# One wide select for three in units 9 to 15, a third leaf on ScalarE, and another order of the leaves

### Which function is being tuned?

```python
x = x + tanh(g_xattn[0]) * (fake_quant(layernorm(x)) @ fake_quant(ctx))      # K = N = 2048
h = layernorm(x)
# w_l: every weight is one of 16 values of its output row, picked by 4 bits
idx = b0 | b1 << 1 | b2 << 2 | b3 << 3                                       # from qweight's planes
w_l = take_along_axis(lut4, idx, axis=1)                                     # (2048, 2048)
w_h = take_along_axis(lut8, idx8, axis=1)                                    # for tokens with norm(x) > 64
y = where(norm(h) > 64, h @ w_h.T, h @ w_l.T) + bias                         # kernel computes w_l
x = x + tanh(g_ffn[0]) * y
```

### What does the change do?

Units 10 to 15 use another order, in which leaves 3, 5 and 7 are all freed by the fourth select count, and ScalarE makes leaves 0, 3 and 5 in that order (before: 3, then 0), GpSimd 1, 7, 2, 6 and 4. From unit 9 on the three selects by bit 1 of the leaf pairs (2, 3), (4, 5) and (6, 7) are one instruction over a strided view, which waits for all six leaves and counts for three. Unit 9 has the wide select with the old order and the old shares.

```diff
+WIDE = 9
+BEHIND_WIDE = ((0, 0), (1, 1), (3, 4), (5, 4), (7, 4), (2, 5), (6, 6), (4, 7))
+def leaf_order(n):
+    return BEHIND_WIDE if n > WIDE else ONE_BY_ONE      # ONE_BY_ONE is the old LEAF_ORDER
 def act_leaves(n):
-    return (0, 3) if n >= 9 else (0,) if n == 0 else ()
+    return (5, 3, 0) if n > WIDE else (0, 3) if n == WIDE else (0,) if n == 0 else ()
...
+                def choose_odd(first):
+                    for i in range(first, LEAVES):
+                        made(i)
+                    pairs = leaf[:, first:].rearrange("p (a b) n -> p a b n", b=2)[:, :, :, part]
+                    count = (LEAVES - first) // 2
+                    bits = mk_bytes[:, 0:1, part].broadcast_to([P, count, part.stop - part.start])
+                    V.copy_predicated(pairs[:, :, 0], bits, pairs[:, :, 1]).then_inc(selected, count)
...
                 choose(0, 1, 1, fresh=(0, 1))
                 yield
+                if n >= WIDE:
+                    choose_odd(2)
+                    yield
+                    choose(0, 2, 2, results=4)
+                    yield
+                    choose(4, 2, 6, results=4)
+                    yield
+                else:
...                                                     # the old five selects
```

More of the change, by code:

```diff
@@ L77 @@
 BITS = 0x01010101
-LEAF_ORDER = ((0, 0), (1, 1), (3, 2), (2, 3), (5, 4), (7, 5), (6, 6), (4, 7))
+WIDE = 9
+ONE_BY_ONE = ((0, 0), (1, 1), (3, 2), (2, 3), (5, 4), (7, 5), (6, 6), (4, 7))
+BEHIND_WIDE = ((0, 0), (1, 1), (3, 4), (5, 4), (7, 4), (2, 5), (6, 6), (4, 7))
+def leaf_order(n):
+    return BEHIND_WIDE if n > WIDE else ONE_BY_ONE
 def act_leaves(n):
-    return (0, 3) if n >= 9 else (0,) if n == 0 else ()
+    return (5, 3, 0) if n > WIDE else (0, 3) if n == WIDE else (0,) if n == 0 else ()
 def pool_leaves(n):
-    return [i for i, _ in LEAF_ORDER if i not in act_leaves(n)]
+    return [i for i, _ in leaf_order(n) if i not in act_leaves(n)]
 def act_made(n, i):
@@ L335, in leaf_made @@
             def leaf_made(n, i):
-                freed = dict(LEAF_ORDER)[i]
+                freed = dict(leaf_order(n))[i]
                 if i == 0:
@@ L420, in leaves @@
                     if i:
-                        act.wait_ge(selected, SELECTS * (n - 1) + dict(LEAF_ORDER)[i])
+                        act.wait_ge(selected, SELECTS * (n - 1) + dict(leaf_order(n))[i])
                     A.activation(first_leaf(n) if i == 0 else leaf[:, i], b0_bytes(n), ACT.Identity,
@@ L729, in choose @@
                     V.copy_predicated(L[dst][:, part], mk_bytes[:, bit - 1, part], L[src][:, part]).then_inc(selected, 1)
+                def choose_odd(first):
[5 more added lines that the diff above has]
+                    V.copy_predicated(pairs[:, :, 0], bits, pairs[:, :, 1]).then_inc(selected, count)
                 choose(0, 1, 1, fresh=(0, 1))
                 yield
[L733 to L742, removed]
+                if n >= WIDE:
[6 more added lines that the diff above has]
+                else:
+                    choose(2, 1, 3, fresh=(2, 3))
+                    yield
+                    choose(0, 2, 2, results=2)
+                    yield
+                    choose(4, 1, 5, fresh=(4, 5))
+                    yield
+                    choose(6, 1, 7, fresh=(6, 7))
+                    yield
+                    choose(4, 2, 6, results=5)
+                    yield
                 if n == LAST and part.start:
```

### Where does the old version spend its time?

How to read it: one execution, slowest core, us unless ns; L and a number is a source line. 1 busy time by engine, 2 the same in 40 slices (tenths; PEclk the granted TensorE clock), 3 DMA queues, 4 the chain that set the end, 5 groups by cost and what they waited for, 6 DMA issues and landing times.

```text
span 230.1 us, 3205 instructions; the slowest of 8 cores (226.8 to 230.1 us)
## 1 busy us (share of the span) xinstructions
PE 195.2 (85%) x1122; PEld 112.7 (49%) x1122; DVE 201.6 (88%) x314; ACT 137.3 (60%) x136; POOL 162.1 (70%) x149
## 2 busy tenths in 40 slices
PE   0004979999999999987997599999999999599994
PEld 0003546454444545655894489745554545145441
DVE  3998899689998999969889999999999999797921
ACT  8438696997886935776338558453627422537230
POOL 8593099946766884699599997993979777684000
PEclk9999999999999999997999999999999999799999
DMA  4999989899999200000000101010010100000011
GB/s 70 320 336 328 340 264 286 253 249 306 336 346 290 87 4 0 3 0 3 0 3 0 45 0 48 0 46 4 0 46 0 48 0 0 12 35 29 20 46 46
DMA packets 13507, 24.45 MB, mean 106 GB/s; under 512 B 2736, under 2 KB 3760, under 8 KB 12976
## 3 DMA queue, kind: packets, MB, share of 16 engines
q1 hardware_dynamic: 13488, 24.19, 33.4%
HBM read 22.09 MB, written 2.10 MB: 105 GB/s over the span
## 4 chain that ended last, share of the span: by engine, by line
PE 39%; DVE 28%; POOL 13%; issue 11%; DMA 3%; ACT 3%; SPq 1%; DVEq 0%; POOLq 0%; ACTq 0%
PE acc L983 23%; DVE leaf L729 18%; POOL leaf L343 11%; DVE st L764 4%; DMA xs<-x 3%; PE acc L1015 3%; PE acc L1017 3%; PE acc L1016 3%; PE tp L907 3%; DVE mk L708 2%; POOL q_area L377 2%; PE tp L914 1%; PE acc L981 1%; ACT leaf L423 1%; ACT area L465 1%
## 5 line engine op out<-in xcount | busy, mean ns | idle before, releaser
L343 POOL TENSOR_SCALAR leaf<-b,lutd,lut 128x1024 f32<-128x1024 uint8 x113 | 133.9, 1195 | 27.9 <-DVE leaf L729 24.7
L729 DVE COPY_PREDICATED leaf<-mk,leaf 128x1024 f32<-128x1024 uint8 (+2 forms) x120 | 143.2, 1236 | 5.7 <-ACT leaf L423 2.8
L983 PE MATMUL acc<-area,q_area 128*128 128x512 f16 x256 | 61.9, 387 | 0.6 <-ACT area L465 0.5
L983 PEld LDWEIGHTS acc<-area,q_area 128*128 128x128 f16 x256 | 25.2, 99 | 29.9 <-issue 1.7
L465 ACT ACTIVATE area<-area,par,der 128x2048 uint8<-128x2048 f32 x16 | 33.2, 2090 | 3.5 <-DMA area<-ctx 3.5
L481 ACT ACTIVATE area<-tp 128x1024 f16<-128x1024 f32 (+2 forms) x10 | 8.5, 853 | 34.0 <-PE tp L907 34.0
L1015 PE MATMUL acc<-area 128*128 128x512 f16 x64 | 25.0, 390 | 2.7 <-ACT q_area L503 2.7
L1016 PE MATMUL acc<-area 128*128 128x512 f16 x64 | 24.8, 387 | 0.0
L1017 PE MATMUL acc<-area 128*128 128x512 f16 x64 | 24.8, 387 | 0.0
L423 ACT ACTIVATE leaf<-b,lut,lutd 128x1024 f32<-128x1024 uint8 x15 | 17.8, 1231 | 2.8 <-DVE b L695 2.8
L995 PE MATMUL acc<-area,wT_lower 128*128 128x256 f16 x64 | 18.2, 285 | 1.2 <-ACT area L515 1.2
(11 more groups left out here) (119 smaller groups left out, 255.6 us busy)
## 6 DMA issues: line engine op xcount, KB each, us to landing
area<-ctx SPq DMA_DIRECT2D x16, 1024.0 KB, 10.4
xs<-x SPq DMA_DIRECT2D x4, 1024.0 KB, 13.1
out<-q_area SPq DMA_DIRECT2D x8, 256.0 KB, 2.2
qw<-planes SPq DMA_DIRECT2D x4, 256.0 KB, 6.1
lut<-lut SPq DMA_DIRECT2D x1, 64.0 KB, 3.7
par<-par SPq DMA_DIRECT2D x1, 3.0 KB, 3.0
bia<-bias SPq DMA_DIRECT2D x1, 4.0 KB, 14.5
```

The lines of the kernel that those rows point to most:

```text
L343: G.tensor_scalar(leaf[:, i] if i else first_leaf(n), b0_bytes(n), lutd[:, n // 2, i:i + 1], lut[:, n // 2, 2 * i:2 * i + 1], ALU.mult, AL ...
L729: V.copy_predicated(L[dst][:, part], mk_bytes[:, bit - 1, part], L[src][:, part]).then_inc(selected, 1)
L983: last = T.matmul(bank(c, t), q1T[:, t, k], q2[:, c % 2, k], start=k == 0, stop=k == KT - 1)
```

### What were the times without the change?

| what | value |
|---|---|
| time, median of 3 | 232.07 us |
| the profiled execution: its time, its span | 232.1 us, 230.1 us (core 5) |
| busy: TensorE, VectorE, ScalarE, GpSimd | 85%, 88%, 60%, 70% of the span |
| 120 selects on VectorE (L729) | 143.2 us |
| 113 leaves on GpSimd (L343) | 133.9 us, 1195 ns each |
| 15 leaves on ScalarE (L423) | 17.8 us, 1231 ns for 128 x 1024 with the mean over all |
| spans of cores 0 to 7 | 226.8, 228.6, 228.3, 226.8, 229.8, 230.1, 226.9, 227.2 us |
| mean granted TensorE clock of cores 0 to 7 | 0.999, 0.992, 0.992, 0.999, 0.984, 0.983, 0.999, 0.999 |
| TensorE busy in 150 to 186 us | 36.00 of 36.00 us |
| TensorE busy in 186 to 198 and 198 to 210 us | 10.26 and 10.77 of 12 us |

### What happened to the run time?

Change in run time: +1.2%.

The changed kernel takes 234.19 us (median of 6, 233.31 to 238.24) against 232.12 us before (median of 6, 230.43 to 236.34). The ratio is 1.0124, 95% interval 1.0082 to 1.0167: slower, by about 2.9 us on 232 us, and inside the predicted range. Medians count every execution; ratios leave out those in which one die was disturbed, so the two can differ a little.

The account below looks back on a forecast made before the run. TensorE was taken to set the end from about 150 us, with ScalarE's work ahead of ffn(12) on the path. 232.07 + 1.2 (third leaf) + 0.2 (copy of unit 14) = 233.4 us, range 231.2 to 236.0.

Parts of the forecast that it names:

- The limit: TensorE from about 150 us: busy to 186 us, unit 14's selects end 2.8 us before its transpose, so VectorE's saving shortens nothing.
- The pause: TensorE's idle time ahead of ffn(12): a third ScalarE leaf of 1.18 us before output 4's scaling grows 2.71 to about 3.9 us.
- VectorE's detour: VectorE, unit 14: leaf 0 first, so selects start about 1.2 us earlier, wait for leaf 5, end about where they did.
- The copy of unit 14: ScalarE, next unit: three leaves stand ahead of this copy, which had almost no slack; charged 0.2 us.
- The clock, the term that was missed: TensorE behind ffn(12)'s wait: a longer wait can bring the slower clock to more cores or make it last longer; unpriced.
- the sum of 1.4 us: Whole kernel: 1.2 us for the third leaf ahead of the scaling plus 0.2 us for unit 14's copy, added to 232.07 us.
- strongest way to end not slower: TensorE behind ffn(12)'s wait: slow clock misses all cores, worth about 3.3 us, giving about 230.1 us despite the longer wait.

### Why was the prediction right on the mechanism and short on the clock?

**The limit.** The prediction said that TensorE sets the end from 150 us on, that the selects run 2.8 us ahead of it, and that the wide select would therefore bring nothing. That held. With the wide select and the new order, but ScalarE making only two leaves, the kernel took 231.6 us, ratio to before 0.999 (0.9954 to 1.0026), while unit 13's selects fell from 8.91 to 8.80 us.

**The pause.** It said that a third leaf of 1.18 us in front of the scaling of output 4 would lengthen TensorE's pause ahead of ffn(12) from 2.7 to about 3.9 us. It measured 3.84 us. This longer pause, with the lower clock that follows it, is the main cause of the loss. With the scaling put ahead of the three leaves in that one step, the changed kernel took 230.47 us instead of 234.19 us (ratio to before 0.995, 0.9912 to 0.9989), with the pause at 0.46 us. With the third leaf and the old seven selects it took 234.07 us, ratio 1.0096 (1.0062 to 1.0129). In the kernel before, one more activation in front of that scaling, whose result nobody reads, gave the same pause of 3.84 us.

**VectorE's detour.** It said that unit 14 would start earlier, wait for leaf 5 and end where it did. It ended at 207.43 us against 207.36 us, after a wait of 1.20 us.

**The copy of unit 14.** The prediction charged 0.2 us because three leaves stand ahead of that copy in the next step. It measured 0.03 us on the chain that ended last, as the copy ended just as TensorE came to need it.

**The clock, the term that was missed.** The prediction named the lower clock behind the pause and said that it could spread to more cores or last longer, but put nothing for it into the sum of 1.4 us. The measured rise was 2.1 us by medians and 2.9 us by the ratio. In the two profiles the clock was under 1.00 between 196 and 206 us on 2 of 8 cores before and on 7 of 8 after, and on three of those seven it was 0.66 instead of 0.83: on core 1 all twelve matmuls between the pause and the next transpose started 0.43 us apart instead of 0.22 us, which is 12 x 0.21 = 2.5 us. In the kernel before, the slowest core had such starts 0.43 us apart only from 198.97 to about 201.7 us, six or seven matmuls.

In the two profiles the slowest core had this stretch at 0.83 both times and ended 1.1 us later (230.1 and 231.2 us); but in the four slower executions of the changed kernel that can be compared, the slowest core's mean clock was 0.978 or 0.971 instead of 0.985, and it ended at 231.8 to 234.3 us. No trace of those executions was kept, but in the profile of the kernel with the third leaf and the old selects a core with the earlier slow stretch (between 105 and 110 us) and with 0.66 in 196 to 206 us had a mean clock of 0.978 and ended at 231.6 us. So the longer slow stretch, where it meets the earlier one, is the likely rest of the loss.

Filling the pause with matmuls settled that the slow stretch comes of the idle engine: ffn(12) started no earlier, all eight cores kept the full clock behind the pause, and the changed kernel took 231.84 us instead of 234.19 us. The kernel before, filled in the same way, took 230.72 us. The 1.12 us between the two (0.6 us by their ratios to the kernel before) is the longer pause alone. What the kernels themselves differ by beyond that, 0.95 us by medians (2.07 - 1.12) and about 2.2 us by the ratios, is the clock.

The Trainium skill, in "TensorE: Matmul & The Clock Gate", section "Wait — 56ns, not 53.3ns?", gives 426.7 ns from start to start of 512-column matmuls at the lower level (1.2 GHz) and 215.7 ns at the upper one (2.4 GHz). The rows agree, with 0.43 and 0.22 us. Its section "What's actually happening" says that a gate sets the clock by how busy TensorE has recently been; the filled pause agrees, as the same delay with the engine kept busy left the clock at 1.00 on all cores.

**The price of the slow stretch, which was read too high.** The prediction's strongest way to end not slower was that the slow stretch behind the pause misses all cores; it priced that at 3.3 us, the distance of the slowest core (230.1 us) from the cores at clock 0.999 (226.8 us), and came to 230.1 us. That distance holds two slow stretches. Cores 1, 2, 4 and 5 of the kernel before also had one between 97 and 135 us, and cores 1 and 2, which had only that, ended at 228.6 and 228.3 us. So the earlier stretch is worth about 1.6 us and the one behind the pause another 1.2 to 1.8 us. With the pause filled, the slow stretch behind it did miss all cores of the changed kernel, and it took 231.84 us and not 230.1 us.

**What was not seen.** The 2.8 us by which the selects ran ahead were partly a product of the pause itself. With the pause cut to 0.46 us, TensorE waited 1.75 us for unit 14's selects, so moving the scaling won less than the 3.38 us that it took off the pause: two of its three cores at full clock ended at 226.1 us, where the one such core of the changed kernel ended at 227.6 us.

**Open.** Which cores drop their clock after a pause of a given length was not settled: in the kernel before, six of eight cores kept the full clock through the same 2.71 us, and in the changed one core 0 kept it through 3.84 us. What brings the earlier slow stretch, between 97 and 135 us, on some cores and not on others was not tested.

### What carries over to other kernels?

Before moving work to an engine with a low busy share, look at what stands behind it in program order: ScalarE was busy for 60% of the span, and 1.2 us more in one of its steps delayed a small scaling that TensorE waited for. A pause of the limiting engine costs its length and, here, 2.0 to 2.9 us more of lower clock behind it on the cores that it strikes (229.6 to 230.5 us against the 227.6 us of the core that kept its clock), and with eight cores the time goes by the unluckiest one. So put what releases TensorE first, and count slack again once the pause that made it is gone. When you price a lower clock by comparing cores, look for it in every stretch: here half of the 3.3 us between the slowest and the fastest cores came from another stretch.

### What was new about the hardware?

Work that nobody reads can pay: 16 matmuls of 3.62 us in a pause of 3.84 us made the changed kernel 2.35 us faster. One select of 3072 columns took 3.58 to 3.66 us, where three of 1024 in a row took 3.83 to 3.91 us, so joining saved 0.2 to 0.3 us for two instructions. Lengthening the pause by 1.13 us did not only put more cores at the lower clock but kept three of them there about twice as long (a clock of 0.66 over the 10 us instead of 0.83).
